# Two adjacent PSUM banks read by one instruction in the attention tiles of a two-layer network

**Profile.** One profiled execution on the slowest core, in us unless ns is written; L12 is line 12 of the kernel. 1 busy time (PEld: TensorE's weight loads), 2 busy tenths in 40 slices (PEclk: granted clock), 3 DMA queues, 4 the chain that ended last, 5 costly groups with the idle time before them and its releaser, 6 DMA issues.

```text
span 665.3 us, 10120 instructions
## 1 busy us (share of the span) xinstructions
PE 584.6 (88%) x3408; PEld 453.8 (68%) x3408; DVE 466.1 (70%) x997; ACT 317.7 (48%) x969; POOL 164.7 (25%) x228
## 2 busy tenths in 40 slices
PE   2899799978997999684569999999998899999996
PEld 0554366657876888363447687778776788888885
DVE  5847757777999999526776888887566456646444
ACT  1665356542332332301589899999978211121110
POOL 1134800111010101167754135000004255600000
PEclk9999899997998999876779999999999999999999
DMA  8200141200264999943334264000000000001000
GB/s 305 105 1 0 35 142 38 82 27 2 81 209 138 278 289 286 349 125 100 90 71 44 27 61 56 9 0 1 1 1 1 0 1 1 1 0 34 1 1 32
DMA packets 23362, 50.33 MB, mean 76 GB/s; under 512 B 5520, under 2 KB 8720, under 8 KB 22800
## 3 DMA queue, kind: packets, MB, share of 16 engines
q1 hardware_dynamic: 18960, 37.10, 17.9%
q0 software_dynamic: 4352, 12.59, 9.5%
HBM read 44.43 MB, written 5.24 MB: 75 GB/s over the span
## 4 chain that ended last, share of the span: by engine, by line
PE 53%; DVE 20%; ACT 14%; issue 5%; DMA 4%; SPq 3%; DVEq 0%; ACTq 0%
PE bank L1881 13%; PE bank L1854 7%; ACT arena L740 4%; PE bank L1329 3%; DVE spot L1062 3%; PE bank L1508 3%; PE bank L1587 2%; PE bank L1473 2%; PE bank L1752 2%; PE bank L1697 2%; DMA arena<-in_w 2%; SPq L328 2%; ACT arena L522 2%; ACT arena L711 1%; ACT arena L765 1%
## 5 line engine op out<-in xcount | busy, mean ns | idle before, releaser
L846 ACT ACTIVATE arena<-bank 128x512 f32<-128x512 f32 x32 | 19.2, 599 | 109.3 <-PE bank L1881 109.3
L1298 DVE TENSOR_TENSOR arena<-arena,bank 128x512 f32<-128x512 f32 x32 | 22.0, 688 | 59.2 <-ACT arena L846 59.2
L1524 PE MATMUL bank<-spot,h_hi 128*128 128x256 f32 x224 | 56.6, 293 | 6.1 <-DVE spot L1062 6.0
L448 POOL TENSOR_TENSOR low<-arena,gu_hi 128x128 fp32r<-128x128 f32 x56 | 26.0, 495 | 124.1 <-DVE dn_hi L1247 124.1
L1524 PE MATMUL bank<-spot,h 128*128 128x256 f32 x224 | 55.2, 286 | 0.0
L1524 PEld LDWEIGHTS bank<-spot,h_hi 128*128 128x128 f32 x224 | 43.4, 194 | 11.9 <-DVE spot L1062 11.5
L1881 PE MATMUL bank<-h_hi,low 128*128 128x512 f32 x128 | 50.1, 391 | 0.0
L1881 PE MATMUL bank<-h_hi,gu_hi 128*128 128x512 f32 x112 | 44.4, 396 | 1.8 <-issue 0.9
L577 ACT ACTIVATE arena<-bank,arena 128x256 f32<-128x256 f32 x32 | 16.3, 561 | 59.0 <-PE bank L1524 55.8
L431 POOL DMA_INDIRECT arena<-expert_out,arena x32 | 32.3, 1009 | 48.1 <-DVE arena L1154 25.2
L1881 PE MATMUL bank<-h_low,gu_hi 128*128 128x512 f32 x112 | 44.2, 394 | 0.0
(11 more groups left out here) (325 smaller groups left out, 1659.1 us busy)
## 6 DMA issues: line engine op xcount, KB each, us to landing
arena<-in_wgu SPq DMA_DIRECT2D x32, 384.0 KB, 4.4
arena<-in_wd SPq DMA_DIRECT2D x32, 192.0 KB, 5.1
expert_out<-arena POOLq DMA_DIRECT2D x16, 256.0 KB, 5.4
arena<-in_w SPq DMA_DIRECT2D x1, 2048.0 KB, 10.2
arena<-in_wmod SPq DMA_DIRECT2D x1, 1536.0 KB, 15.1
arena<-in_w_in SPq DMA_DIRECT2D x1, 1288.0 KB, 8.7
arena<-in_x SPq DMA_DIRECT2D x1, 1024.0 KB, 5.8
arena<-in_wmod SPq DMA_DIRECT2D x1, 1024.0 KB, 12.0
```

What stands on the lines that cost most here:

```text
L448: pool.tensor_tensor(rounded(w[:, j, cols]), w[:, j, cols], rounded(gu_hi[i][:, a, j]), ALU.subtract)
L1298: link(dve.tensor_tensor(it[n % 3], gl[n % 3], bank[2 * (n % 3) + 1][:, :], ALU.mult))
L1524: ins = pe.matmul(bank[g % 2][:, 2 * P * j:2 * P * (j + 1)], rounded(part[:, j * P:(j + 1) * P]), rounded(spot[g % 2][:, t, :]), start=t = ...
```

**Timings so far.**

- median of 3 runs: 668.08 us (666.73 to 669.64)
- profiled execution: its own time, its span: 666.92 us, 665.3 us
- granted TensorE clock, mean: 0.962 of full speed
- PE busy: 584.6 us (88%), 3408 instructions
- PEld busy: 453.8 us (68%)
- DVE busy: 466.1 us (70%), 997 instructions
- ACT busy: 317.7 us (48%), 969 instructions
- POOL busy: 164.7 us (25%)
- chain that ended last, by engine: PE 53%, DVE 20%, ACT 14%, issue 5%, DMA 4%, SPq 3%

**Reference program.**

```python
q = h @ wq_comp @ wq_up                                  # 1024 x 2048, 16 heads of 128
q = _rmsnorm(_apply_partial_rope(q, cos, sin), q_norm_w)
k = _rmsnorm(_apply_partial_rope(h @ wk, cos, sin), k_norm_w)
v = h @ wv                                               # one k and v for all heads
mask = (diff >= 0) & (diff < WIN)
scores = jnp.einsum('bhtd,bsd->bhts', q, k) * scale
scores = jnp.where(mask[None, None], scores, -1e30)
probs = jax.nn.softmax(jnp.concatenate([scores, sink], axis=-1), axis=-1)
attn = jnp.einsum('bhts,bsd->bhtd', probs[..., :t], v)
x = attn.transpose(0, 2, 1, 3).reshape(b, t, G, H // G * D)
x = jnp.einsum('btgi,gio->btgo', x, out_w1).reshape(b, t, G * INTER) @ out_w2
```

**Patch.** The eight banks become one PSUM tensor of 4096 float32 a partition, in the physical order 7, 0, 1, 2, 5, 3, 6, 4, so that banks (5, 3), (0, 1), (7, 0), (2, 5), (1, 2) and (3, 6) are neighbours and `two(i, j)` is one view of 1024 elements. Five pairs of ScalarE copies and two pairs of VectorE maxima in each tile become one instruction each. The second half of the attended values, `attend_b`, moves from banks (0, 2) to banks (1, 2). Bank 1 is also where `queries_T_1` of the next tile has been transposed to, so `attend_b` of tile t no longer waits for `qcT_ready`, which `copy_narrow` raises, but for `qT_ready` at 5t + 9, which `copy_queries_T_1` of tile t + 1 raises. No stage changes its place in its engine's order, except that `copy_queries_2` and `copy_queries_3`, which stood together, are one call.

```diff
@@ -37,7 +37,14 @@
 
         with nc.sbuf_tensor("arena", [P, ARENA], f32) as arena:
             pass
-        bank = [ctx.enter_context(nc.psum_tensor(f"bank{i}", [P, 512], f32)) for i in range(8)]
+        ORDER = (7, 0, 1, 2, 5, 3, 6, 4)
+        banks = ctx.enter_context(nc.psum_tensor("banks", [P, 4096], f32))
+        bank = [banks[:, 512 * ORDER.index(i):512 * ORDER.index(i) + 512] for i in range(8)]
+
+        def two(i, j):
+
+            assert ORDER.index(j) == ORDER.index(i) + 1
+            return banks[:, 512 * ORDER.index(i):512 * ORDER.index(i) + 1024]
 
         def at(offset, *dims, parts=P):
 
@@ -676,11 +683,11 @@
                 act.activation(qT[:, :, 4:8, :].rearrange("p s a b -> p a s b"),
                                bank[1][:, :].rearrange("p (a s b) -> p a s b", a=4, s=2), ACT.Copy).then_inc(qT_ready, 1)
 
-            def copy_queries_2(t):
+            def copy_queries_23(t):
                 act.wait_ge(q_mm, 2 * t + 1)
                 if t >= 1:
                     act.wait_ge(qT_mm, 5 * t - 1)
-                act.activation(qk[:, 8:12, :].rearrange("p a b -> p (a b)"), bank[5][:, :], ACT.Copy).then_inc(q_copied, 1)
+                act.activation(qk[:, 8:16, :].rearrange("p a b -> p (a b)"), two(5, 3), ACT.Copy).then_inc(q_copied, 2)
 
             def copy_queries_T_2(t):
                 act.wait_ge(qT_mm, 5 * t + 4)
@@ -688,12 +695,6 @@
                     act.wait_ge(s_mm, 2 * t)
                 act.activation(qT[:, :, 8:12, :].rearrange("p s a b -> p a s b"),
                                bank[3][:, :].rearrange("p (a s b) -> p a s b", a=4, s=2), ACT.Copy).then_inc(qT_ready, 1)
-
-            def copy_queries_3(t):
-                act.wait_ge(q_mm, 2 * t + 1)
-                if t >= 1:
-                    act.wait_ge(qT_mm, 5 * t - 3)
-                act.activation(qk[:, 12:16, :].rearrange("p a b -> p (a b)"), bank[3][:, :], ACT.Copy).then_inc(q_copied, 1)
 
             def copy_queries_T_3(t):
                 act.wait_ge(qT_mm, 5 * t + 2)
@@ -745,16 +746,13 @@
                 act.wait_ge(PT_mm, 2 * t + 1)
                 if t >= 1:
                     act.wait_ge(av_mm, 2 * t)
-                act.activation(PT[:, 0:4, :].rearrange("p a b -> p (a b)"), bank[0][:, :], ACT.Copy)
-                act.activation(PT[:, 4:8, :].rearrange("p a b -> p (a b)"), bank[1][:, :], ACT.Copy).then_inc(PT_ready, 1)
+                act.activation(PT.rearrange("p a b -> p (a b)"), two(0, 1), ACT.Copy).then_inc(PT_ready, 1)
 
             def copy_attended_a(t):
                 act.wait_ge(av_mm, 2 * t + 1)
                 if t >= 2:
                     act.wait_ge(out_mm, t - 1)
-                for i, o in enumerate((bank[7], bank[0])):
-                    ins = act.activation(aT[t % 2][:, 8 * i:8 * i + 8, 0:64], o[:, :].rearrange("p (a b) -> p a b", b=64), ACT.Copy)
-                ins.then_inc(av_ready, 1)
+                act.activation(aT[t % 2][:, :, 0:64], two(7, 0).rearrange("p (a b) -> p a b", b=64), ACT.Copy).then_inc(av_ready, 1)
 
             def exponents_b(t):
                 act.wait_ge(mx_ready, 2 * t + 2)
@@ -769,16 +767,13 @@
             def copy_probs_T_b(t):
                 act.wait_ge(PT_mm, 2 * t + 2)
                 act.wait_ge(av_mm, 2 * t + 1)
-                act.activation(PT[:, 0:4, :].rearrange("p a b -> p (a b)"), bank[2][:, :], ACT.Copy)
-                act.activation(PT[:, 4:8, :].rearrange("p a b -> p (a b)"), bank[5][:, :], ACT.Copy).then_inc(PT_ready, 1)
+                act.activation(PT.rearrange("p a b -> p (a b)"), two(2, 5), ACT.Copy).then_inc(PT_ready, 1)
 
             def copy_attended_b(t):
                 act.wait_ge(av_mm, 2 * t + 2)
                 if t >= 2:
                     act.wait_ge(out_mm, t - 1)
-                for i, o in enumerate((bank[0], bank[2])):
-                    ins = act.activation(aT[t % 2][:, 8 * i:8 * i + 8, 64:128], o[:, :].rearrange("p (a b) -> p a b", b=64), ACT.Copy)
-                ins.then_inc(av_ready, 1)
+                act.activation(aT[t % 2][:, :, 64:128], two(1, 2).rearrange("p (a b) -> p a b", b=64), ACT.Copy).then_inc(av_ready, 1)
 
             def copy_mlp_rows_T(t):
                 act.wait_ge(h4T_mm, t + 1)
@@ -829,9 +824,7 @@
                 if s < T:
                     keys(s)
                 if s < T:
-                    copy_queries_2(s)
-                if s < T:
-                    copy_queries_3(s)
+                    copy_queries_23(s)
                 if s < T:
                     copy_queries_1(s)
                 if s < T:
@@ -1210,9 +1203,7 @@
                 if t >= 1:
                     dve.wait_ge(p_ready, 2 * t - 1)
                 m, e = mx[0], es[0]
-                for i, o in enumerate((bank[0], bank[1])):
-                    ins = dve.tensor_reduce(m[:, 4 * i:4 * i + 4], o[:, :].rearrange("p (a b) -> p a b", b=P), AX, ALU.max)
-                link(ins)
+                link(dve.tensor_reduce(m, two(0, 1).rearrange("p (a b) -> p a b", b=P), AX, ALU.max))
                 link(dve.scalar_tensor_tensor(m, m, -1.0, rx[t % 2][:, 0:8], ALU.mult, ALU.mult))
                 link(dve.tensor_tensor(m, m, nsinks, ALU.min))
                 dve.tensor_tensor(e, sinks_s, m, ALU.add).then_inc(mx_ready, 1)
@@ -1229,9 +1220,7 @@
                 if t >= 1:
                     dve.wait_ge(p_ready, 2 * t)
                 m, e = mx[1], es[1]
-                for i, o in enumerate((bank[3], bank[6])):
-                    ins = dve.tensor_reduce(m[:, 4 * i:4 * i + 4], o[:, :].rearrange("p (a b) -> p a b", b=P), AX, ALU.max)
-                link(ins)
+                link(dve.tensor_reduce(m, two(3, 6).rearrange("p (a b) -> p a b", b=P), AX, ALU.max))
                 link(dve.scalar_tensor_tensor(m, m, -1.0, rx[t % 2][:, 8:16], ALU.mult, ALU.mult))
                 link(dve.tensor_tensor(m, m, nsinks, ALU.min))
                 dve.tensor_tensor(e, sinks_s, m, ALU.add).then_inc(mx_ready, 1)
@@ -1747,8 +1736,8 @@
                 pe.wait_ge(PT_ready, 2 * t + 2)
                 pe.wait_ge(v_ready, t + 1)
                 pe.wait_ge(av_ready, 2 * t + 1)
-                pe.wait_ge(qcT_ready, min(t + 3, T))
-                for i, o in enumerate((bank[0], bank[2])):
+                pe.wait_ge(qT_ready, min(5 * t + 9, 5 * T))
+                for i, o in enumerate((bank[1], bank[2])):
                     ins = pe.matmul(o[:, :], V_own[t % 2], PT[:, 4 * i:4 * i + 4, :])
                 ins.then_inc(av_mm, 1)
```

**Estimate beforehand.** The prediction took the chain on which TensorE and ScalarE take turns as the bound: +5.7 us for seven new waits less 0.6 us for mergers, net +5.1 us, giving 673.2 us, range 670.4 to 675.2 us.

**Effect.** Run time went up by 0.73%.

| | before | after |
|---|---|---|
| median of 6 runs each (lowest to highest) | 667.84 us (665.36 to 669.64) | 672.25 us (671.38 to 673.91) |
| ratio after / before, 95% interval | | 1.0073 (1.0049 to 1.0097) |
| span of the profiled execution | 665.3 us | 670.1 us |
| instructions PE, DVE, ACT in the profile | 3408, 997, 969 | 3395, 981, 929 |
| start of the first and the sixth `attend_b` in the trace | 352.77, 469.43 us | 353.04, 473.48 us |

The change made the kernel 4.4 us slower, by the interval 0.5% to 1.0%. ACT lost the 40 instructions and DVE the 16 that were to go; the 13 missing on PE are records that the trace lacks, since no TensorE instruction was removed (the weight loads, PEld, number 3408 in both).

The account below looks back on a forecast made before the run.

Parts of the forecast that it names:

- the wait lies on the chain: Attention steps: TensorE runs without a gap and ScalarE waits 0.70 us for it, so any TensorE delay passes on in full.
- What the delay consists of: `attend_b`: copy ends at 400.05, 0.04 us to start, 2.00 to end, less 0.04 for a merged copy: 0.82 us later.
- Seven equal waits: `attend_b` in every tile but the last: the new wait costs 0.82 us each, +5.7 us in all.
- What the mergers bring: ScalarE copies: 0.05 us saved per merged pair, one or two a tile on the chain, about 0.08 us a tile, 0.6 in all.
- this third part: Merged copy ahead of the awaited copy of queries on ScalarE: takes 0.04 us off the delay of `attend_b`.
- The strongest way to no slowdown: ScalarE copies: all five mergers count at 0.13 us, 0.65 us a tile, 5.2 in all, leaving 668.6 us; no separate chance.
- merged readers hold both banks to their end: Rival posed with the follow-up runs: loss sits in merged instructions or bank order, not the wait; no chance given.
- The merged maxima: Two VectorE maxima pairs a tile: run while TensorE and ScalarE hold the chain, counted as nothing.

**Why the prediction was right.**

The main cause of the measured outcome, 4.4 us slower, is one semaphore wait. To read two neighbouring banks at once, the second half of the attended values (`attend_b`) moved into the bank where queries of the next tile lie transposed, so it now waits until ScalarE has copied them out. The kernel before with that wait alone added took 672.98 us against 666.86 us; the changed kernel without the move, and so without the wait, took 665.6 us. The whole change took 672.25 us against 667.84 us.

- **The forecast was 5.1 us slower (673.2 us); 4.4 us were measured**, with an interval of 0.5% to 1.0%. In the traces one attention step grew from 23.33 to 24.09 us, 0.76 us. The forecast had 0.82 us for the wait less 0.08 us for the mergers, 0.74 us a step, for seven steps. From the matmuls ahead of the first `attend_b` to the first of the MLP the traces differ by 5.3 us (174.09 to 179.38), closer to the forecast than the medians are; the interval of the medians, 3.3 to 6.5 us, holds both.
- **That the wait lies on the chain: right.** The prediction took it from ScalarE's 0.70 us of idle time at the end of TensorE's run: ScalarE waits for TensorE there, so TensorE has no slack. The step grew by 0.91 us with the wait alone, and by 0.86 us from the kernel with the mergers alone (23.23) to the changed one (24.09). Nothing downstream in these steps took any of it back. With the awaited copy moved 0.48 us earlier, one place ahead in ScalarE's order, the step was 0.49 us shorter: delay and step go one to one.
- **What the delay consists of: right in its sum, off in its parts.** The prediction let `attend_b` start 0.04 us after the copy and take 2.00 us. It started 0.14 us after and took 1.95 us until the next stage. Of the 0.86 us in the changed kernel, 0.61 us is idle time on TensorE. Another 1.95 - 1.72 = 0.23 us is overlap that is lost: before, `attend_b` ran on the heels of the keys and values and held the chain for 1.72 us only, with its first weights loaded beside their matmuls (the load at 399.14 us, their last matmul until 399.51 us). Here the wait cost the gap and the restart. In the kernel with the wait alone, where the copy ahead isn't merged, the idle time was 0.68 us, and 0.68 + 0.23 = 0.91 us is what its step grew by.
- **Seven equal waits: six are, the seventh costs more.** In the tile before the last, `attend_b` already waited for the copy of its own inputs before the change, with 0.30 us of idle time. After it, the wait for the queries left 1.31 us idle, 1.01 us more, and the distance to this `attend_b` from the one ahead of it grew by 1.08 us (21.74 to 22.82), not by 0.74. The last distance then came out 0.28 us shorter (20.14 to 19.86), of which the mergers alone bring 0.19 us (19.95). The two together make 0.80 us, so the whole hardly shows it.
- **What the mergers bring: right, and small.** The prediction priced a merged copy at 0.05 us and put 0.08 us a step on the chain. A pair of 512-element copies spans 1.09 us and the merged one 1.02 or 1.03 (1.14 and 1.08 us for the transposed probabilities of half a), so 0.06 to 0.07 us each; with four of the five pairs merged and the old wait the step was 0.10 us shorter. Under the new wait the copy of the transposed probabilities of half b lies on the chain too, and merging saved 0.15 us a step (24.24 with the wait alone, 24.09 in the changed kernel); the prediction had this third part at 0.04 us. Whether the kernel as a whole gained from the mergers isn't resolved (ratio 0.9986, 0.9969 to 1.0003). The Trainium skill's page "ScalarE: Activation LUTs", section "What ACT_TABLE_LOAD costs", gives 186 ns plus 0.833 ns an element for an activation with immediate scale and bias, by which the copies would take an estimated 0.61 and 1.04 us; the trace has 0.60 and 1.02. Not all of the fixed part comes back when two become one, since successive copies already overlap: they start 0.48 us apart and last 0.60.
- **The strongest way to no slowdown, in which all five mergers count and save 0.13 us each: didn't come about.** (The rows it was worked out from, 0.60 against a spacing of 0.48, give 0.12.) Each saved about half of that, and the copies that ScalarE does while it is going to wait for TensorE anyway save nothing: in the changed kernel ScalarE idles 0.82 us for TensorE right behind the merged copy of the queries.
- **That merged readers hold both banks to their end, or that neighbouring banks disturb each other**, had no part in it: with the order of the banks, four merged copies and both merged maxima in place and the wait gone, the loss was gone; with the wait alone and nothing merged it was there. The Trainium skill's page "PSUM — Partial Sum Buffer", section "PSUM bank collisions raise a hardware error", has the rule to guard PSUM by bank (and quadrant of partitions) with semaphores, not by address. No run here leaves the guard out, so none shows what it prevents; what the trace shows is its price, 0.61 us of idle TensorE a step.

The merged maxima saved nothing on the chain of these steps: two of 0.69 us spanned 1.29 us and the merged one takes 1.22, and VectorE waits for TensorE ahead of it, 1.65 us in one step of the kernel after. Only in the step of the last tile does the chain pass a maximum, of 1.30 us before and 1.24 after, 0.06 us once.

**What to carry to other kernels.**

Count what a merged instruction demands of the memory before what it saves: here 0.07 us a pair was to be had, and the bank that made one of five pairs adjacent brought a wait of 0.9 us a step. Check for each buffer that moves which engine empties it last and at what place in its order, and compare that time with the time at which the writer starts; the trace of the kernel before holds both. When four of five mergers bring no wait and one does, keep the four, even if their gain, 0.10 us a step here, is too small to show in the whole time.

**What the runs showed of the hardware that was not expected.**

- The TensorE stage that came to start from a wait paid twice, the gap of 0.61 us and its own length: `attend_b`, the same four matmuls, held the chain 1.72 us when it followed other matmuls and 1.95 us when it followed a wait.
- The lag from the end of a ScalarE copy to the waiting matmul was 0.14 us after `copy_queries_T_1` and 0.04 us after `copy_probs_T_b`, for the same TensorE stage and in the same kernels. The 0.14 us was the same in every step. The runs don't tell why; where the wait stands in the list of the stage's waits, and the layout that the copy writes, both differ.
- A ScalarE copy or a VectorE maximum over two PSUM banks took no longer an element than one over a single bank: 1.02 us for 1024 elements against 0.60 for 512, and 1.22 against 0.69.
